# Attention step of a fused transformer kernel: the order of attend and relative products

## Chip, core and metric

The kernel runs on one core of a Trainium2 chip. The metric is the device time of one execution in microseconds (us); lower is better.

## The reference

Images are cut into patches, normalised and projected to tokens, and text tokens are joined to them: 273 positions, each with a sequence of 32 (the batch of the images), width 192. Then attention with relative positions runs over each group of 32, with 8 heads of 96, followed by a feed-forward layer; then a layer of routed experts. What the change touches is inside the attention:

```python
q = jnp.einsum('tbf,hfa->bhta', src, w_q)      # k, v alike
logits = jnp.einsum('bhqa,bhka->bhqk', q, k) / D_QKV ** 0.5
pos = _rel_pos_logits(qp, rel_emb)             # q times the relative embeddings, then skewed
logits = logits + pos
probs = jax.nn.softmax(logits, axis=-1)
o = jnp.einsum('bhqk,bhka->bhqa', probs, v)    # "attend"
attn_out = jnp.einsum('bhta,haf->tbf', o, w_o)
```

## The kernel before

After an embedding phase of some 190 us, 23 groups of 12 positions (3 tiles of 128 rows: `TILES`) go through a software pipeline, followed by an expert phase from about 1450 us on. The pipeline has `STEPS` = 23 groups and 26 steps, numbered i from 0. In step i the front part (`front`, steps 0 to 22) computes q, k, v, relative products and logits of group i; the back part (`back`, 1 to 23) does the attend products, output projection and feed-forward of group i-1; a third part (`ra`, 2 to 24) the routing rows of group i-2, a fourth (`rb`, from 3 on) the choice of experts of group i-3. `nxt` prepares group i+1.

Each engine has its own `step` function whose instructions it runs in the written order, with semaphores between engines; no planner changes it. TensorE's order in a step: `qk_proj` (12 units), `attend` and `rel_proj`, `out_proj` of tiles 0 and 1, `z_turn`, `out_proj` of tile 2, `v_proj`, `z_main`, `scores`, `x1_t`, `src_t`, `ranks`, `ffn1`, `g_turn`, `second`, `ffn2`.

`attend(s, t)` (L844) writes two PSUM banks for a tile, k = 2t and 2t+1, each with four heads. The six products of a step take the three back banks `bk` in turn (`bk_of`, `ring_back`). In `ring_back` a product waits until the use three places earlier in the ring is released, which for an attend product is

```python
if who == "att":
    pe.wait_ge(o_done, s * 6 + n + 1)
```

so k = 3, 4 and 5 wait for the first, second and third increment of `o_done`. An attend bank is read twice: ScalarE copies it to `o_hi` (`evac_back`, L1017), then VectorE subtracts to form `o_lo` (`o_lo_of`, L1463), which increments `o_done`.

`rel_proj(s, t)` is five matmuls (by `five`, L805) into one of three front banks `fr`. ScalarE copies the result to `relp` (`evac`, L1013), SP stores it to DRAM (`rel_d`, L703) and, after all three stores are issued, reads it back skewed as `pos` (L709). VectorE's `extract` (L1474) adds `pos` to the logits.

VectorE's order around the attend products is fixed as well:

```python
o_lo_of(j, 0)                  # two subtractions, k = 0, 1
if ra: z_shift(r)
if rb: choose_scores(b)        # L1371 to L1375, each waits for the one before
o_lo_of(j, 1)                  # k = 2, 3
if nxt: src_shift(n)           # L1240
if rb: choose_groups(b)        # L1360 to L1381
o_lo_of(j, 2)                  # k = 4, 5
if rb: choose_experts(b, 1 - u)
```

Of the kernel before, what the change touches and what calls it, by code (L numbers as in the profile page):

```python
# [23 lines left out]
TILES = 3  # L24
# [22 lines left out]
def wait(eng, sem, value):  # L47

    if not isinstance(value, int) or value > 0:
        eng.wait_ge(sem, value)  # L50
# [483 lines left out]
def attention_phase(nc, block, T, hs, pay, out, pre, rt, places, head, embed):  # L534
# [27 lines left out]
    with ExitStack() as ctx:  # L562
# [191 lines left out]
        def _(pe):  # L754
# [10 lines left out]
            def ring_back(i, name, k=0):  # L765

                at, p = i, PLACE[name, k]
                while True:
                    at, p = (at, p - 3) if p >= 3 else (at - 1, p - 3 + RING)
                    if isinstance(at, int) and at < 0:  # L770
                        break
                    who, n = RING_USES[p]
                    if running(at, who):
                        released(at - STAGE[who], who, n)
                        break
                return bk[:, PLACE[name, k] % 3, :]
# [55 lines left out]
            def rel_proj(s, t):  # L832
                five(ring_front(s, RELS + t)[:, :], xs(tile(t)), [r_hi[:, :], r_hi[:, :], r_lo[:, :], r_low[:, :],
                                                                  r_low[:, :]]).then_inc(front_done, 1)

            def attend(s, t):
                if t == 0:
                    pe.wait_ge(bd_done, s + 1)
                    pe.wait_ge(front_free, (s + 1) * FRONT)
                for k in (2 * t, 2 * t + 1):  # L840
                    bank = ring_back(s + 1, "att", k)
                    for q in range(4):
                        hd = 4 * (k % 2) + q
                        m = pe.matmul(bank[0:DQ, tile(q)], v[:, k // 2, DQ * hd:DQ * hd + DQ],  # L844
                                      bd[:, k // 2 * HEADS + hd, :], start=True, stop=True)
                    m.then_inc(back_done, 1)
# [109 lines left out]
            def step(i, u, front, back, nxt, ra, rb):  # L956
                nonlocal z_at
                j, n, r, b, z_at = i - 1, i + 1, i - 2, i - 3, u
                if front:
                    qk_proj(i)  # L960
                for t in range(TILES):
                    if back:
                        attend(j, t)
                    if front:
                        rel_proj(i, t)
                if back:
                    out_proj(j, (0, 1))
                if ra:
                    z_turn(r)
                if back:  # L970
                    out_proj(j, (2,))
                if front:
                    v_proj(i, range(4))
                if ra:
                    z_main(r)
                if front:
                    v_proj(i, (4, 5))
                    scores(i, 0)
                    scores(i, 1)
                if back:  # L980
                    x1_t(j)
                if nxt:
                    src_t(n)
                if rb:
                    ranks(b)
                if front:
                    scores(i, 2)
                if back:
                    ffn1(j, range(3))
                if ra:  # L990
                    g_turn(r)
                if back:
                    ffn1(j, range(3, 6))
                if ra:
                    second(r)
                if back:
                    ffn2(j)
# [12 lines left out]
        def _(act):  # L1010
# [53 lines left out]
            def step(i, u, front, back, nxt, ra, rb):  # L1064
                j, n, r = i - 1, i + 1, i - 2
                if i == 4:
                    act.dma_start(out[ROUTED:, :], T["pads"][:, 0:D]).then_inc(pad_out, 16)
                    for slot in range(NSLOT):
                        at = slot * SLOT_ROWS + EXPERTS * REGION
                        act.dma_start(pay[at:at + EXPERTS * 128, :], T["pads"][EXPERTS * 128:, :]).then_inc(pad_out, 16)  # L1070
                if front:
                    wait(act, last_in, i * 16 * UNITS)
                    for k in range(UNITS):
                        which, hd, _, _ = unit(k)
                        evac(i, 2 + k, qk[:, which, hd, :], fr[:, bank_of(2 + k), 0:ROWS])
                    if i == 0:
                        embed.over(act)
                for t in range(TILES):
                    if back:
                        for k in (2 * t, 2 * t + 1):  # L1080
                            evac_back(j, k, o_hi[:, t, 4 * (k % 2):4 * (k % 2) + 4, :],
                                      bk[0:DQ, bk_of("att", k), :].rearrange("p (h r) -> p h r", h=4))
                    if front:
                        wait(act, rel_out[t], i * 16)
                        evac(i, RELS + t, relp[:, t, :, :],
                             fr[:, bank_of(RELS + t), :].rearrange("p (h m) -> p h m", m=RELW)[:, :, 0:REL])
                if ra:
                    z_rows(r, u)
                    z_high(r)
                if i == STEPS:  # L1090
                    split(2)
                    split(3)
                if front:
                    for k in range(6):
                        if k == 4 and ra:
                            first_half(r)
                        evac(i, VS + k, v[:, k // 2, 384 * (k % 2):384 * (k % 2) + 384],
                             fr[:, bank_of(VS + k), 0:384])
                        if k == 2:

                            wait(act, acc_free, i * 6 - 3)
                            act.wait_ge(src_rows, i + 1)
                            act.activation(res[:, :, :], src[:, :, 0:D], ACT.Copy).then_inc(res_done, 1)
                        if nxt and k >= 3:
                            src_of(n, k - 3)
                elif ra:
                    first_half(r)
                if ra:
                    act.wait_ge(xg_done, r + 1)
                    act.activation(sg[:, :, :], hp[:, :, 0, :], ACT.Sigmoid, scale=ALPHA).then_inc(sg_done, 1)  # L1110
                if back:
                    evac_back(j, 6, x_hi[:, :], bk[:, bk_of("x1", 0), 0:ROWS])
                    evac_back(j, 7, x_low[:, :], bk[:, bk_of("x1", 1), 0:ROWS])
                if nxt:
                    src_hi(n)
                for c in range(DFF // 128):
                    if c == 3 and ra:
                        act.wait_ge(gt_done, r + 1)
                        wait(act, y_done, r)
                        act.activation(gT[0:INNER, :], bk[0:INNER, bk_of("gate"), 0:ROWS], ACT.Copy).then_inc(gts_done, 1)  # L1120
                    if isinstance(i, int) and i == 1 and c == 0:
                        act.wait_ge(w_done, 1)
                    if back:
                        evac_back(j, 8 + c, hT[:, c, :], bk[:, bk_of("ff1" if c < 3 else "ff1b", c % 3), 0:ROWS], ACT.Relu,
                                  bias=l1b[:, c:c + 1])
                if front:
                    act.wait_ge(sub_done, i + 1)
                    wait(act, bd_done, i)
                    act.activation(prob[:, :, :], logit[:, :, :], ACT.Exp).then_inc(exp_done, 1)
                if ra:  # L1130
                    act.wait_ge(gate_in, r + 1)
                    act.activation(score[:, :, :], lgt[:, :, :], ACT.Exp).then_inc(gate_exp, 1)
                if i == STEPS - 1:
                    split(0)
                    split(1)
                if i == STEPS:
                    for c in range(4, EXPERTS):
                        split(c)
                if i == 0:
                    act.wait_ge(c_in, 16 * (len(rt.loads) + 5))  # L1140
                    for w, k in ((rt.ws_hi, 0), (rt.ws_low, 1), (rt.ws_tail, 2)):
                        act.activation(w[:, :], raw_s[k], ACT.Copy)
                    act.activation(rt.tri[:, :], raw_tri, ACT.Copy).then_inc(hi_done, 1)
# [789 lines left out]
```

## Time and profile before

| | |
|---|---|
| median of 3 runs | 1806.36 us (1805.59 to 1807.44) |
| the profiled execution | 1809.23 us, its span 1807.3 us |
| TensorE busy | 1651.0 us, 91% |
| VectorE busy | 1246.5 us, 69% |
| ScalarE busy | 937.3 us, 52% |
| GpSimd busy | 678.2 us, 38% |
| mean granted TensorE clock | 0.96 of full speed |

Engines are written PE (TensorE matmul), PEld (its weight loads), DVE (VectorE), ACT (ScalarE), POOL (GpSimd), SPq (SyncE's DMA queue). Busy time is the time in which an engine has an instruction running. Times in a timeline count from the span's start.

### The profile page before, as it was taken

To read this page: it belongs to the slowest core of one execution; us is meant where nothing else is said; L and a number is where in the kernel's file an instruction comes from. 1 tells how busy PE (TensorE), PEld (TensorE's weight loads), DVE (VectorE), ACT (ScalarE), POOL (GpSimd) and SP (SyncE) were. 2 spreads that over 40 slices of the span, in tenths; PEclk is the share of its full clock that TensorE was granted. 3 is DMA by queue.
4 is the path that set the end of the run, shared out by engine and by line. 5 is a ranking of instruction groups with operands and counts; after the bars stand their busy time and mean duration, and the time that the engine had idled before them with its cause. 6 is when DMAs were issued, how large, how long until landed. Compare 5 with 4: busy or idle time off the path is not lost. (4 is left out here: it accounts for less than half of the span.)

```text
span 1807.3 us, 35135 instructions
## 1 busy us (share of the span) xinstructions
PE 1651.0 (91%) x11986; PEld 1587.1 (88%) x11986; DVE 1246.5 (69%) x3748; ACT 937.3 (52%) x1912; POOL 678.2 (38%) x664
## 2 busy tenths in 40 slices
PE   7999799999999999999999999999998628888885
PEld 6999689999999999999999999999998628777874
DVE  5678356777777777777777777777777746665663
ACT  1345345555555555555555655555554515554553
POOL 0345112133322233333232333323233225887787
PEclk9999899999999999999999999999999859998997
DMA  5965321242222322222222222222214235776775
GB/s 221 330 203 182 91 53 41 57 141 73 68 59 55 78 75 63 69 69 60 53 78 75 63 69 69 64 52 75 76 55 111 78 105 106 123 125 111 115 125 70
DMA packets 199830, 170.98 MB, mean 95 GB/s; under 512 B 88414, under 2 KB 186952, under 8 KB 198984
## 3 DMA queue, kind: packets, MB, share of 16 engines
q1 hardware_dynamic: 162104, 126.12, 25.7%
q0 software_dynamic: 28512, 33.33, 10.7%
q10 hardware_dynamic: 9040, 9.29, 1.7%
q8 instruction: 99, 1.62, 0.4%
q14 instruction: 75, 0.61, 0.1%
HBM read 92.32 MB, written 70.52 MB: 90 GB/s over the span
## 5 line engine op out<-in xcount | busy, mean ns | idle before, releaser
L1755 POOL DMA_INDIRECT out<-m_ys,m_pl x152 | 239.1, 1573 | 86.3 <-issue 43.3
L1013 ACT ACTIVATE qk<-fr 128x384 f32<-128x384 f32 x276 | 135.1, 492 | 140.8 <-PE fr L805 140.7
L1178 POOL DMA_INDIRECT m_pay<-pz,idx x138 | 136.8, 992 | 141.4 <-issue 137.9
L1157 POOL TENSOR_TENSOR rstd<-ve,mhalf 128x3 f32<-128x3 f32 x46 | 41.3, 898 | 390.1 <-DVE ve L115 390.1
L497 PE MATMUL acc<-wk,xb 128*128 128x194 f32 x784 | 144.4, 339 | 6.0 <-DMA xb<-in_xw 3.7
L857 PE MATMUL bk<-wo,o_hi 96*128 96x384 f32 x483 | 142.8, 359 | 0.0
L844 PEld LDWEIGHTS bk<-bd,v 128*96 128x96 f32 x1104 | 130.3, 166 | 11.3 <-DVE bd L1261 6.3
L1474 DVE SCALAR_TENSOR_TENSOR logit<-lg,pos 32x256 f32<-32x256 f32 x276 | 115.8, 420 | 35.0 <-DMA pos<-rel_d 20.5
L844 PE MATMUL bk<-bd,v 128*96 128x128 f32 x1104 | 134.3, 276 | 6.0 <-DVE bd L1261 6.0
L899 PE MATMUL bk<-lin,hT 128*128 128x192 f32 x828 | 138.4, 326 | 0.8 <-ACT hT L1017 0.8
L497 PEld LDWEIGHTS acc<-wk,xb 128*128 128x128 f32 x784 | 132.1, 195 | 7.1 <-DMA xb<-in_xw 4.1
L899 PEld LDWEIGHTS bk<-lin,hT 128*128 128x128 f32 x828 | 135.2, 190 | 1.1 <-ACT hT L1017 1.1
L856 PE MATMUL bk<-wo,o_lo 96*128 96x192 f32 x483 | 122.4, 253 | 0.0
L1463 DVE TENSOR_TENSOR o_lo<-bk,o_hi 96x512 fp32r<-96x512 f32 x138 | 94.4, 686 | 40.1 <-ACT o_hi L1017 36.3
L1017 ACT ACTIVATE hT<-bk,l1b 128x384 f32<-128x384 f32 x138 | 80.3, 582 | 73.7 <-PE bk L805 73.7
L1017 ACT ACTIVATE o_hi<-bk 96x512 fp32r<-96x512 f32 x138 | 81.9, 594 | 46.4 <-PE bk L844 46.4
L1013 ACT ACTIVATE v<-fr 128x384 f32<-128x384 f32 x138 | 67.3, 488 | 73.5 <-PE fr L805 73.5
L805 PE MATMUL fr<-s_hi,w_hi 128*128 128x384 f32 x276 | 96.9, 351 | 4.5 <-ACT qk L1013 3.5
L1642 PE MATMUL m_pm<-ident,m_pl 128*128 128x128 f32 x304 | 49.5, 288 | 55.2 <-DMA m_pl<-m_pay 54.9
L1642 PEld LDWEIGHTS m_pm<-ident,m_pl 128*128 128x128 f32 x304 | 37.6, 148 | 66.4 <-issue 27.4
L308 ACT ACTIVATE sq<-xb,cnt 128x1024 f32<-128x1024 f32 x49 | 55.8, 1145 | 75.0 <-DVE ho L445 49.2
L805 PE MATMUL fr<-s_hi,w_lo 128*128 128x384 f32 x276 | 93.4, 339 | 0.0
(312 smaller groups left out, 4911.8 us busy)
## 6 DMA issues: line engine op xcount, KB each, us to landing
xb<-in_xw SPq DMA_DIRECT2D x49, 512.0 KB, 4.1
m_pl<-m_pay SPq DMA_DIRECT2D x152, 130.0 KB, 2.5
rel_d<-relp SPq DMA_DIRECT2D x69, 252.0 KB
qk<-qk SPq DMA_DIRECT2D x276, 48.0 KB, 1.9
pos<-rel_d SPq DMA_DIRECT2D x69, 128.0 KB, 4.9
h<-hs SPq DMA_DIRECT2D x23, 288.0 KB, 3.9
hres<-hs SPq DMA_DIRECT2D x23, 288.0 KB, 3.2
out<-hres SPq DMA_DIRECT2D x23, 288.0 KB, 3.0
```

Of the source, the lines that this page charges most:

```text
L497: m = pe.matmul(acc[:, u, 0:D + 2], xb[:, u, k, :], wk[:, k, :], start=(k == 0), stop=(k == KC - 1))
L805: m = pe.matmul(out, a, b, start=(n == 0), stop=(n == 4))
L844: m = pe.matmul(bank[0:DQ, tile(q)], v[:, k // 2, DQ * hd:DQ * hd + DQ], bd[:, k // 2 * HEADS + hd, :], start=True, stop=True)
L856: pe.matmul(bank[:, 0:D], o_lo[:, t, hd, :], wo[:, hd, 0:D], start=False, stop=False)
L857: m = pe.matmul(bank[:, 0:2 * D], o_hi[:, t, hd, :], wo[:, hd, :], start=False, stop=(hd == HEADS - 1))
L899: m = pe.matmul(bank[:, 0:D], hT[:, c, tile(t)], lin2[:, c, :], start=(c == 0), stop=(c == DFF // 128 - 1))
L1013: act.activation(out, inp, func, **kw).then_inc(front_free, 1)
L1017: act.activation(out, inp, func, **kw).then_inc(back_free, 1)
L1178: pool.indirect_dma_start(pay[:, :], bass.IndirectOffsetOnAxis(ap=idx[:, t, slot:slot + 1], axis=0), pz[:, u, t, :], None).then_inc(scat, 16)
L1463: dve.tensor_tensor(o_lo[:, k // 2, h4, :], bk[0:DQ, bk_of("att", k), :].rearrange("p (h r) -> p h r", h=4), o_hi[:, k // 2, h4, :].bitcas ...
L1474: ins = dve.scalar_tensor_tensor(logit[p, t * HEADS:t * HEADS + HEADS, :], lg[p, t % 2, :].rearrange("p (h c) -> p h c", h=HEADS)[:, :, c: ...
L1755: pool.indirect_dma_start(out[:, :], bass.IndirectOffsetOnAxis(ap=pl[:, n % PL, IDX:IDX + 1].bitcast(U32), axis=0), ys[:, n % YS, :], None ...
```

## The change

In the step functions of TensorE and ScalarE the loop over tiles is split in two: the attend products (and their evacuations) of all three tiles come first, then the relative products (and theirs) of all three tiles. VectorE, GpSimd and SyncE keep their text.

```diff
@@ -961,6 +961,7 @@
                 for t in range(TILES):
                     if back:
                         attend(j, t)
+                for t in range(TILES):
                     if front:
                         rel_proj(i, t)
                 if back:
@@ -1080,6 +1081,7 @@
                         for k in (2 * t, 2 * t + 1):
                             evac_back(j, k, o_hi[:, t, 4 * (k % 2):4 * (k % 2) + 4, :],
                                       bk[0:DQ, bk_of("att", k), :].rearrange("p (h r) -> p h r", h=4))
+                for t in range(TILES):
                     if front:
                         wait(act, rel_out[t], i * 16)
                         evac(i, RELS + t, relp[:, t, :, :],
```

## Rows read from the trace of the kernel before

**Rows 1.** The page, busy time of the engines over the whole span.

```profile
PE 1651.0 (91%) x11986; PEld 1587.1 (88%) x11986; DVE 1246.5 (69%) x3748; ACT 937.3 (52%) x1912; POOL 678.2 (38%) x664
```

**Rows 2.** Busy time in one step: length, engines in the header's order, clock, DMA.

```profile
core 0: us, PE busy (x) PEld busy (x) DVE busy (x) ACT busy (x) POOL busy (x), PEclk, DMA share, GB/s
...
807.00:860.00 53.00, 52.79 (x416) 51.39 (x415) 39.91 (x121) 29.95 (x59) 16.04 (x17) 1.00 0.26 67
```

**Rows 3.** Waits of TensorE in that step: us in total, times, longest.

```profile
PE bk L805 <- DVE x_tail L1483: 0.2, 1, 0.2
```

**Rows 4.** Timeline of TensorE, step 12: start, duration, instruction, count.

```profile
817.89 1.91 PE L844 MATMUL bk<-bd,v 128*96 128x128 f32 x16
...
819.56 0.48 PE L805 MATMUL fr<-r_hi,s_hi 128*128 128x512 f32 x1
...
819.87 0.40 PE L805 MATMUL fr<-r_hi,s_lo 128*128 128x512 f32 x1
...
826.59 0.34 PE L853 MATMUL bk<-wo,o_hi 96*128 96x384 f32 x1
```

**Rows 5.** Timeline of the same stretch, ScalarE and VectorE; brackets: idle before.

```profile
819.59 0.69 DVE L1463 TENSOR_TENSOR o_lo<-bk,o_hi 96x512 fp32r<-96x512 f32 x1 [0.66 <-ACT o_hi L1017]
...
820.47 0.69 DVE L1463 TENSOR_TENSOR o_lo<-bk,o_hi 96x512 fp32r<-96x512 f32 x1 [0.19 <-ACT o_hi L1017]
...
821.99 0.18 DVE L1375 TENSOR_REDUCE gs<-s 128x12 f32<-128x24 f32 x1
...
822.56 1.49 DVE L1463 TENSOR_TENSOR o_lo<-bk,o_hi 96x512 fp32r<-96x512 f32 x2 [0.40 <-ACT o_hi L1017]
...
823.97 0.15 DVE L1240 SCALAR_TENSOR_TENSOR src_nm<-src_mv,src_rstd 128x3 f32<-128x3 f32 x1
...
825.54 1.41 DVE L1463 TENSOR_TENSOR o_lo<-bk,o_hi 96x512 fp32r<-96x512 f32 x2
...
826.85 0.59 ACT L1013 ACTIVATE relp<-fr 128x504 f32<-128x504 f32 x1 [0.62 <-PE fr L805]
```

**Rows 6.** Timeline and busy time of step 23, which has no front part.

```profile
1392.34 8.33 PE L844 MATMUL bk<-bd,v 128*96 128x128 f32 x48 [6.00 <-DVE bd L1261]
...
1398.26 0.18 DVE L1375 TENSOR_REDUCE gs<-s 128x12 f32<-128x24 f32 x1
1398.52 0.69 DVE L1463 TENSOR_TENSOR o_lo<-bk,o_hi 96x512 fp32r<-96x512 f32 x1
...
1400.43 0.42 PE L853 MATMUL bk<-wo,o_hi 96*128 96x384 f32 x1
...
1392.30:1397.00 4.70, 4.66 (x22) 4.66 (x23) 4.32 (x15) 1.18 (x2) 0.72 (x1) 0.50 0.00 0
```

**Rows 7.** Timeline around TensorE's one wait in step 12.

```profile
846.83 0.54 DVE L1483 TENSOR_TENSOR x_tail<-bk,x_low 64x384 fp32r<-64x384 f32 x1
...
847.52 0.41 PE L805 MATMUL bk<-x_hi,l_hi 128*128 128x384 f32 x1 [0.21 <-DVE x_tail L1483]
...
847.77 0.34 PE L805 MATMUL bk<-x_lo,l_hi 128*128 128x384 f32 x1
```

**Rows 8.** Timeline of step 0: first relative product, first instruction behind the third.

```profile
195.43 0.39 PE L805 MATMUL fr<-r_hi,s_hi 128*128 128x512 f32 x1
...
198.88 0.33 PE L805 MATMUL fr<-w_hi,s_hi 128*128 128x384 f32 x1
```

**Rows 9.** Timeline of step 22: first attend product, third subtraction.

```profile
1344.63 1.91 PE L844 MATMUL bk<-bd,v 128*96 128x128 f32 x16
...
1349.30 1.49 DVE L1463 TENSOR_TENSOR o_lo<-bk,o_hi 96x512 fp32r<-96x512 f32 x2
```

**Rows 10.** Timeline: stores and their reader in step 0, then in step 12.

```profile
207.64 1.82 SPq L703 DMA_DIRECT2D rel_d<-relp  x3
...
219.93 3.47 DVE L1474 SCALAR_TENSOR_TENSOR logit<-lg,pos 32x256 f32<-32x256 f32 x8 [20.48 <-DMA pos<-rel_d]
...
821.66 6.31 SPq L703 DMA_DIRECT2D rel_d<-relp  x3
...
843.37 1.72 DVE L1474 SCALAR_TENSOR_TENSOR logit<-lg,pos 32x256 f32<-32x256 f32 x4 [0.50 <-PE lg L876]
```

**Rows 11.** Busy time in a stretch of the expert phase, and its longest wait.

```profile
1544.00:1558.00 14.00, 10.95 (x71) 10.30 (x71) 8.26 (x25) 8.36 (x23) 11.87 (x8) 1.00 0.76 129
...
1554.28 0.63 PE L1642 MATMUL m_pm<-ident,m_pl 128*128 128x128 f32 x4 [1.76 <-DMA m_pl<-m_pay]
```

## The prediction

> **What bounds the kernel now.** I read the page first: TensorE is busy 91% of the span, more than any other engine [rows 1]. Then the busy time of one middle step: TensorE is busy 52.79 of 53 us, while VectorE has 39.91 and ScalarE 29.95 [rows 2]. Then TensorE's own waits in that step: one, of 0.2 us, for VectorE's `x_tail` [rows 3]. So in the 22 steps that have both a front and a back part the end is set by TensorE's stream alone. A microsecond added to it there comes out at the end, and a microsecond saved on another engine is worth nothing. The last views are the order of time on TensorE around the edit [rows 4] and on ScalarE and VectorE beside it [rows 5].
>
> In rows 4 the step's first attend product starts at 817.89; I call this zero and give all later times in the step from it. The eight products of a tile (16 matmuls) take 819.56 - 817.89 = 1.67 us, so each of the two banks takes 0.835. The three attend/relative pairs and the start of the output projection at 826.59 make 8.70, or 2.90 per pair, which leaves 1.23 for a relative product of five matmuls. In step 0 three relative products stand behind each other without attends: 15 matmuls from 195.43 to 198.88, 3.45 us, 0.23 each, 1.15 per tile [rows 8]. The odd 0.08 of 1.23 is the first interval, 819.56 to 819.87 = 0.31 in place of 0.23 [rows 4]: changing from attend to relative products costs 0.08.
>
> **What the change does to TensorE.** No instruction, transfer or wait is added or removed; only the order changes. Step 0 has no attends and step 23 no relative products, so both stay as they are. In steps 1 to 22, the two attend-to-relative changes fewer save 0.16 each step: -3.5 us in all if nothing else happened.
>
> But attend products use three banks in turn. Product bank 3 waits for the first `o_lo` subtraction, 4 for the second, 5 for the third (`o_done`, `ring_back`). Before, a relative product of 1.23 us lay between banks 1 and 2 and again between 3 and 4, and covered these waits. That cover goes. VectorE's times from zero [rows 5]:
>
> - first `o_lo` 819.59 to 820.28: ends at 2.39. Bank 3 would start at 3 x 0.835 = 2.51.
> - second: 820.47 to 821.16, ends at 3.27. Both wait for ScalarE's evacuations of banks 0 and 1, which the edit leaves where they are.
> - then VectorE runs `z_shift` and the five chained steps of `choose_scores`; the last of them starts at 821.99, 4.10. The third `o_lo` came at 822.56 only because it waited for ScalarE (0.40 idle). Now bank 2 is written without a hold by 2.51 and, as bank 0 shows (written by 0.835, subtraction from 1.70), free for the subtraction 0.87 later, at 3.37; so the chain alone holds it. Step 23 shows how it follows when nothing else holds it: the chain's last step at 1398.26, `o_lo` at 1398.52, 0.26 later [rows 6]. So it starts at 4.36 and ends at 5.05.
>
> What a release by VectorE costs TensorE is read from its only wait in the step [rows 7]: `x_tail` ends at 846.83 + 0.54 = 847.37, the matmul starts at 847.52, 0.15 later, and the next follows after 0.25, where this form takes 0.17 in full flow, 0.08 more. Together 0.23. For attend products the trace shows no such release at full clock; nothing is the lower bound (the product cannot start before the subtraction has ended), twice 0.23 the upper, and I take 0.23, since the wait is of the same kind and lies in the same step.
>
> So bank 3 starts at 2.62, bank 4 at 3.27 + 0.23 = 3.50, and bank 5, due at 4.34, at 5.05 + 0.23 = 5.28. It is over at 6.12. Then one change (0.08) and 3.45 of relative products: the output projection starts at 9.64 or 9.65, against 8.70. **That is +0.94 us for each step with `choose_scores` in it**, with the 0.16 already credited. The two small holds before bank 5 add nothing, as bank 5 waits past them.
>
> The Trainium skill ("TensorE: Matmul & The Clock Gate", section on what each phase is for) says that TensorE pulls weight loads ahead of running matmuls where a background buffer is free. By that rule a held product would have its weights ready and the 0.08 would go, 1.6 us less over all steps. The interval of 0.25 in rows 7 speaks for the slower restart after a wait.
>
> Steps 3 to 21 are 19 ordinary steps of this kind: 19 x 0.94 = 17.9. In step 22 VectorE is later against TensorE: the third `o_lo` starts at 1349.30 - 1344.63 = 4.67 and ends at 5.36, 0.31 more, so +1.25 [rows 9]. Steps 1 and 2 have no `choose_scores`: the third `o_lo` starts at 3.37 and ends at 4.06, its release with 0.23 is at 4.29, bank 5 starts when due, 4.34, and the projection at 8.70: zero. Sum: 17.9 + 1.25 = **+19.1 us**.
>
> **What stands behind this on the other engines.** Bank 5's hold also holds everything queued behind it on TensorE: three relative products, then the projection. VectorE's later `o_lo` do not bite: the fourth ends near 5.67, `src_shift` and `choose_groups` take 825.54 - 823.97 = 1.57 before the last two [rows 5], which end near 8.5, before the projection that needs the sixth. ScalarE's three `relp` evacuations come later; the last one, before done at 826.85 + 0.59, is about 0.95 later, as much as TensorE itself, so `z_rows` and `z_turn` keep their distance. Nothing later gives the time back, since VectorE and ScalarE wait for TensorE at each stage and the rest moves with it.
>
> SP's queue: the first store of `relp` was issued at 821.66, 2.10 after its product's start. Now the first product starts at 6.12, the store at 8.22 (826.1), 4.4 us later, and three stores follow each other closely. VectorE wants the first `pos` at 843.37 + 0.94 = 844.3, so 18.2 us remain. In step 0 three stores were issued together from 207.64, and VectorE, which stood waiting for them, went on at 219.93: 12.3 us [rows 10]. 5.9 us are left, and the other two tiles are wanted later still. Cost nothing; if that cover were gone, each missing microsecond would cost one per step.
>
> **Rivals.**
>
> *The holds are hidden and only the saving is left (faster).* This needs VectorE's third `o_lo` to end at 4.175 - 0.23 = 3.95, where rows 5 and 6 give 5.05; break-even is at 4.11. For it: before the change the same subtraction released nobody late. Against it: five dependent steps lie ahead of it in program order. Price: 22 x -0.16 = -3.5, 1802.9 us. Chance 7%, a little under half of that (3%) with about as much hold as saving, so no difference.
>
> *The delay is given back at `x_tail`.* If VectorE and ScalarE did not slip with TensorE, its 0.21 of idle could absorb as much: 22 x 0.21 = 4.6, leaving 1820.9. Against it: the work ahead of `x_tail` is itself released by TensorE. 5%.
>
> *The clock falls.* In step 23 TensorE had been idle for 6.00 us, and its granted clock was 0.50, the lower of its two levels (1.2 GHz), from 1392.3 to 1397.0; the six attend banks took 8.09 us in place of 5.01 [rows 6]. If each new hold did that, 20 x 3.1 = 62 more: about 1887. Against it: in the expert phase TensorE idles 1.76 us in one piece and 3.05 of 14 in all, at a granted clock of 1.00, 2.4 GHz [rows 11]. The new hold is under 1 us. 3%. The Trainium skill (same page, "A second HAM failure mode: psum-queue depth-cycling") tells of a kernel in which small idles between groups that cycle through PSUM banks made the clock swing; the pattern would be this one, and rows 11 are against it here.
>
> *The stores come too late.* If three stores and the reads took twice the 12.3 us of step 0, 24.6 - 18.2 = 6.4 us would be missing in each of 22 steps: about 1966. 3%.
>
> **The numbers.** The profiled execution took 1809.23 us with a span of 1807.3; the difference of 19.1 is added to the median 1806.36: 1825.5. Bounds: release costs nothing, 19 x 0.71 + 1.02 = 14.5, 1820.9; release costs 0.46, 19 x 1.17 + 1.48 = 23.7, 1830.1. The forecast has 82%. I widen to 1819 to 1831 for the give-back case and small errors. A difference under 0.2% (3.6 us) cannot be told from none: faster 4%, same 3%, slower 93%.
>
> **What would show it.** In the trace after, TensorE should have a wait of 0.8 to 1.1 us in 20 steps before the sixth attend bank, released by `o_lo`; waits of 0.1 before banks 3 and 4; relative products 1.15 apart; a step of 53.6 in place of the 52.7 us that lie between the attend starts of steps 12 and 22 on the mean (1344.63 - 817.89 over 10); `o_lo` directly behind `choose_scores`; a granted clock of 1.00 in the steps; steps 1, 2 and 23 unchanged. I am wrong if the wait is absent, if VectorE waits for `pos` in middle steps, or if the time between projection and next step shrinks.

## The result and the profile after

The changed kernel takes 1820.93 us (median of 6, 1819.17 to 1825.43) against 1806.43 for the kernel before (6 runs): ratio 1.0085, 95% interval 1.0071 to 1.0098, or 14.5 us slower. The profiled execution has a span of 1823.3 us against 1807.3.

TensorE's waits over the whole execution (us in total, times, longest) have one new entry of size, and the old one for `x_tail` stands beside it:

```profile
PE bk L844 <- DVE o_lo L1465: 11.0, 22, 0.7
...
PE bk L805 <- DVE x_tail L1485: 5.8, 22, 0.8
```

The timeline of step 12 on TensorE, its weight loads, ScalarE and VectorE:

```profile
824.92 4.53 PE L844 MATMUL bk<-bd,v 128*96 128x128 f32 x40
...
829.97 1.11 PE L844 MATMUL bk<-bd,v 128*96 128x128 f32 x8 [0.52 <-DVE o_lo L1465]
830.84 0.48 PE L805 MATMUL fr<-r_hi,s_hi 128*128 128x512 f32 x1
...
834.34 0.34 PE L853 MATMUL bk<-wo,o_hi 96*128 96x384 f32 x1
```

```profile
829.97 0.90 PEld L844 LDWEIGHTS bk<-bd,v 128*96 128x96 f32 x8 [0.74 <-DVE o_lo L1465]
```

```profile
825.99 0.59 ACT L1018 ACTIVATE o_hi<-bk 96x512 fp32r<-96x512 f32 x1 [0.38 <-PE bk L844]
826.86 0.59 ACT L1018 ACTIVATE o_hi<-bk 96x512 fp32r<-96x512 f32 x1 [0.28 <-PE bk L844]
827.74 0.59 ACT L1018 ACTIVATE o_hi<-bk 96x512 fp32r<-96x512 f32 x1 [0.28 <-PE bk L844]
```

```profile
826.62 0.69 DVE L1465 TENSOR_TENSOR o_lo<-bk,o_hi 96x512 fp32r<-96x512 f32 x1 [0.68 <-ACT o_hi L1018]
827.49 0.69 DVE L1465 TENSOR_TENSOR o_lo<-bk,o_hi 96x512 fp32r<-96x512 f32 x1 [0.19 <-ACT o_hi L1018]
...
829.01 0.18 DVE L1377 TENSOR_REDUCE gs<-s 128x12 f32<-128x24 f32 x1
829.23 1.28 DVE L1465 TENSOR_TENSOR o_lo<-bk,o_hi 96x512 fp32r<-96x512 f32 x2
```

Count from the first attend product, 824.92. Five banks (40 matmuls) run without a wait. The last step of `choose_scores` starts at 4.09, the third subtraction at 4.31 and, at 0.69, ends at 5.00; the sixth bank starts at 5.05. The relative products start at 5.92 and the projection at 9.42, where rows 4 have 8.70. A step, attend start to attend start, is (1359.14 - 824.92) / 10 = 53.42 us against 52.67:

```profile
1359.14 2.78 PE L844 MATMUL bk<-bd,v 128*96 128x128 f32 x24
1362.18 1.99 PE L844 MATMUL bk<-bd,v 128*96 128x128 f32 x16 [0.26 <-DVE o_lo L1465]
...
1364.51 1.11 PE L844 MATMUL bk<-bd,v 128*96 128x128 f32 x8 [0.35 <-DVE o_lo L1465]
...
1368.88 0.34 PE L853 MATMUL bk<-wo,o_hi 96*128 96x384 f32 x1
```

That is step 22, where VectorE is later; TensorE waits twice there, for the fourth and the sixth bank, and needs 9.74 instead of 8.70. (Rows 9 don't show that by themselves: 4.67 is also what rows 5 give for step 12, 822.56 - 817.89, but there VectorE waited for ScalarE, and in step 22 it didn't.) Step 1, without `choose_scores`, has no wait: the attends start at 242.63 and the projection at 251.29, 8.66:

```profile
242.63 5.40 PE L844 MATMUL bk<-bd,v 128*96 128x128 f32 x48
...
251.29 0.34 PE L853 MATMUL bk<-wo,o_hi 96*128 96x384 f32 x1
```

TensorE is busy 52.27 of 53 us in a middle step in place of 52.79 [rows 2], at an undiminished granted clock:

```profile
core 0: us, PE busy (x) PEld busy (x) DVE busy (x) ACT busy (x) POOL busy (x), PEclk, DMA share, GB/s
807.00:860.00 53.00, 52.27 (x411) 50.74 (x410) 39.10 (x120) 29.84 (x59) 15.66 (x18) 1.00 0.24 65
```

The stores of `relp` now start at 832.95, 8.03 after the step's zero, and VectorE's first use of `pos`, at 851.12, still waits for TensorE:

```profile
832.95 2.78 SPq L703 DMA_DIRECT2D rel_d<-relp  x3
```

```profile
851.12 1.72 DVE L1476 SCALAR_TENSOR_TENSOR logit<-lg,pos 32x256 f32<-32x256 f32 x4 [0.49 <-PE lg L876]
```

### The profile page after: what moved, and what is told of

Its sections match the earlier page's. It is cut to its first block and busy times, and to the rows that moved or that the text cites. A ratio compares the mean times of both kernels' runs of the same rounds, so it can differ in the third digit from the quotient of the medians.

```text
span 1823.3 us, 35135 instructions
## 1 busy us (share of the span) xinstructions
PE 1652.9 (91%) x11986; PEld 1586.8 (87%) x11986; DVE 1244.8 (68%) x3748; ACT 938.0 (51%) x1912; POOL 678.2 (37%) x664
## 5 line engine op out<-in xcount | busy, mean ns | idle before, releaser
L844 PEld LDWEIGHTS bk<-bd,v 128*96 128x96 f32 x1104 | 125.4, 165 | 22.4 <-DVE o_lo L1465 15.7
L805 PE MATMUL fr<-s_lo,w_hi 128*128 128x384 f32 x276 | 93.6, 339 | 0.0
```

Source lines behind the costliest of these rows:

```text
L805: m = pe.matmul(out, a, b, start=(n == 0), stop=(n == 4))
```

## The experiments

**Taking the cause away.** In the changed kernel, VectorE's third subtraction goes ahead of `choose_scores`:

```diff
 o_lo_of(j, 0, 1)                     # banks, no longer tiles
 if ra: z_shift(r)
+if back: o_lo_of(j, 2)
 if rb: choose_scores(b)
-if back: o_lo_of(j, 2, 3)
+if back: o_lo_of(j, 3)
```

> The changed kernel, but VectorE makes the third o_lo subtraction ahead of choose_scores instead of behind it; nothing else moves. Theory (bank 5 waits for the third o_lo, which the chained choose_scores holds back): the subtraction ends near 4.0 us after the step's first attend product, bank 5 does not wait, attend start to output projection falls from 9.42 us to about 8.66, as in step 1 of the changed kernel, and the time is that of the kernel before or a hair less, 1804 to 1807 us. Rival (the loss comes from the relative products and their stores being later, or from ScalarE's order): the step stays long and the time stays near 1821 us. Rival (the saving of 0.16 us per step for fewer switches is real): 1803 us or less.

Measured: 1807.79 us, ratio to the kernel before 1.0009 (1.0000 to 1.0018). VectorE and TensorE in step 12:

```profile
817.81 0.69 DVE L1465 TENSOR_TENSOR o_lo<-bk,o_hi 96x512 fp32r<-96x512 f32 x1
...
818.41 0.16 DVE L1373 TENSOR_REDUCE m<-score 128x3 f32<-128x24 f32 x1
```

```profile
814.36 5.40 PE L844 MATMUL bk<-bd,v 128*96 128x128 f32 x48
...
823.02 0.34 PE L853 MATMUL bk<-wo,o_hi 96*128 96x384 f32 x1
```

The subtraction ends at 817.81 + 0.69 - 814.36 = 4.14, all 48 matmuls run without a wait, and the projection starts at 8.66. In steps 3 to 21 the whole loss is gone with TensorE's and ScalarE's new order still in place. So that order itself, the later relative products and the later stores cost nothing that shows (the interval leaves room for 0.2%); and the supposed 0.16 us of saving per step is not there either: 8.66 against 8.70 is 0.04.

In step 22 about half of the loss stays:

```profile
1340.72 2.78 PE L844 MATMUL bk<-bd,v 128*96 128x128 f32 x24
1343.76 2.86 PE L844 MATMUL bk<-bd,v 128*96 128x128 f32 x24 [0.26 <-DVE o_lo L1465]
...
1349.90 0.34 PE L853 MATMUL bk<-wo,o_hi 96*128 96x384 f32 x1
```

The fourth bank waits for the first subtraction, which this edit doesn't move, and the projection starts at 9.18: 0.48 later than 8.70, once per execution. The prediction had no such wait in it.

**More of the cause.** `src_shift` and `choose_groups`, too, go ahead of the third subtraction:

```diff
 if rb: choose_scores(b)
-if back: o_lo_of(j, 2, 3)
 if nxt: src_shift(n)
 if rb: choose_groups(b)
-if back: o_lo_of(j, 4, 5)
+if back: o_lo_of(j, 2, 3, 4, 5)
```

> The changed kernel, with more of the cause: VectorE also does src_shift and choose_groups before the third o_lo subtraction. Theory: the subtraction comes 1.2 to 1.6 us later in the 20 steps that have choose_groups, bank 5 waits that much longer, and the time rises by 24 to 32 us over the changed kernel, to 1845 to 1853 us. Rival (the third subtraction is not what holds the step): no change from 1821 us.

Measured: 1861.17 us, ratio 1.0294 (1.0278 to 1.0310), some 8 us above the expected range. In step 12 the hold is as forecast, and the projection starts at 853.18 - 842.15 = 11.03, 1.61 more than in the changed kernel:

```profile
842.15 4.53 PE L844 MATMUL bk<-bd,v 128*96 128x128 f32 x40
848.78 1.11 PE L844 MATMUL bk<-bd,v 128*96 128x128 f32 x8 [2.10 <-DVE o_lo L1465]
...
853.18 0.34 PE L853 MATMUL bk<-wo,o_hi 96*128 96x384 f32 x1
```

In step 4, with the same wait, it takes 411.88 - 399.26 = 12.62:

```profile
399.26 4.53 PE L844 MATMUL bk<-bd,v 128*96 128x128 f32 x40
405.89 1.45 PE L844 MATMUL bk<-bd,v 128*96 128x128 f32 x8 [2.10 <-DVE o_lo L1465]
406.99 0.78 PE L805 MATMUL fr<-r_hi,s_hi 128*128 128x512 f32 x1
407.56 0.63 PE L805 MATMUL fr<-r_hi,s_lo 128*128 128x512 f32 x1
407.99 0.63 PE L805 MATMUL fr<-r_lo,s_hi 128*128 128x512 f32 x1
...
411.88 0.34 PE L853 MATMUL bk<-wo,o_hi 96*128 96x384 f32 x1
```

The second and third matmul of the relative products come 0.43 apart there in place of 0.23, and the busy-time rows give the mean granted clock (third number from the right) behind the wait of step 4 and of step 12:

```profile
405.90:408.00 2.10, 2.10 (x11) 1.91 (x12) 1.13 (x3) 0.59 (x1) 0.00 (x0) 0.65 0.00 0
...
848.70:853.20 4.50, 4.42 (x24) 3.79 (x25) 3.72 (x11) 1.78 (x3) 0.00 (x0) 1.00 0.01 3
```

Five of the 20 steps (3, 4, 7, 13 and 17) take 12.6 and the others 11.0 to 11.3; 5 x 1.6 = 8 us is what the expectation lacked.

**Most of the cause.** `choose_experts` goes ahead as well, which tells whether these five steps come from the length of the hold:

```diff
 if rb: choose_groups(b)
+if rb: choose_experts(b, 1 - u)
 if back: o_lo_of(j, 2, 3, 4, 5)
-if rb: choose_experts(b, 1 - u)
```

> The changed kernel with choose_experts, too, ahead of the third o_lo subtraction. In the kernel with only choose_groups ahead, TensorE idled 2.1 us at bank 5 in each of 20 steps, and in 5 of them its granted clock then fell to 0.50 and the stretch took 1.6 us longer. choose_experts takes 2.56 us. Theory (the hold costs its own length, and the clock falls more often as it gets longer): hold near 4.7 us, granted clock 0.50 behind it in most of the 20 steps, 1861 + 20 x 2.6 = 1913 plus up to 15 x 1.6 to 2.5, 1930 to 1950 us. Rival (the five slow steps had nothing to do with the length of the hold): about as many slow steps as before, near 1913 us.

Measured: 1953.38 us, ratio 1.0795 (1.0773 to 1.0817). TensorE and its clock behind the wait of step 12, then the clock in the last 1.7 us of the wait of step 4:

```profile
878.52 4.53 PE L844 MATMUL bk<-bd,v 128*96 128x128 f32 x40
887.62 2.02 PE L844 MATMUL bk<-bd,v 128*96 128x128 f32 x8 [4.58 <-DVE o_lo L1465]
...
887.70:892.00 4.30, 4.30 (x18) 3.80 (x19) 1.75 (x3) 1.19 (x2) 0.00 (x0) 0.68 0.00 0
...
409.30:411.00 1.70, 0.00 (x0) 0.00 (x0) 1.56 (x7) 0.00 (x0) 0.00 (x0) 0.50 0.00 0
```

The hold is 4.58, close to the 4.7 of the forecast. It is 2.48 longer than in `k2_late`, so without a clock change the projection would start at 11.03 + 2.48 = 13.5 from zero. All 20 steps take 14.8 to 16.4, so each loses 1.3 to 2.9 us more. In the nine steps that lose more than 2 the clock was at its lower level for at least the last 0.65 us of the wait already, as in step 4; in the others it fell within 0.6 us of the wait's end. Against `k2_late` that is 20 x 2.48 = 50 from the hold and 42 - 8 = 34 from the clock, 84 of the 92 us between the medians; the rest lies outside these 20 steps. The time is 3 us above the range; the direction and the size speak for the theory.

**One relative product as cover.** Both engines take attend 0, attend 1, relative 0, attend 2, relative 1, relative 2:

```diff
 for t in range(TILES):
     if back: attend(j, t)
+    if front and t == 1: rel_proj(i, 0)
-for t in range(TILES):
+for t in (1, 2):
     if front: rel_proj(i, t)
```

> TensorE's and ScalarE's order is attend of tiles 0 and 1, relative product 0, attend of tile 2, relative products 1 and 2; VectorE as before. Theory: banks 3 to 4 of 6 still follow each other closely, but one relative product of 1.14 us before bank 4 is enough to let the third o_lo (ready 5.0 us after the first attend product) come before bank 5 (due at 4 x 0.875 + 1.14 + 0.875 = 5.5): no wait, 1804 to 1808 us. Rival (each lost cover costs its share): about half of the loss remains, 1813 us.

Measured: 1808.13 us, ratio 1.0005 (0.9991 to 1.0019). In step 12 the projection starts at 8.68, without a wait of TensorE:

```profile
814.68 3.66 PE L844 MATMUL bk<-bd,v 128*96 128x128 f32 x32
...
819.33 1.91 PE L844 MATMUL bk<-bd,v 128*96 128x128 f32 x16
...
823.36 0.34 PE L853 MATMUL bk<-wo,o_hi 96*128 96x384 f32 x1
```

One relative product ahead of the fifth bank covers as much as the two before; the loss isn't shared out over the covers, since in these steps only the sixth bank has something to wait for. (In step 22 the wait for the fourth bank stays here too, 0.23 us.)

**ScalarE's half alone.** ScalarE takes the new order, TensorE keeps the old one.

```diff
 # TensorE
 for t in range(TILES):
     if back: attend(j, t)
-for t in range(TILES):
     if front: rel_proj(i, t)
```

> Half of the change: ScalarE evacuates all attend banks first and the relative products last, so relp, its stores and pos come later, while TensorE keeps the alternating order of before. Theory (TensorE's hold at bank 5 is the whole loss): as before, 1804 to 1808 us, with the first store of relp some 3.5 us later. Rival (the later stores and reads, or ScalarE's order, cost time): part of the 14.5 us appears, 1810 us or more.

Measured: 1808.36 us, ratio 1.0011 (0.9998 to 1.0024). With the step's first attend product at 818.77, the stores start 8.85 later, where rows 4 and 10 have 821.66 - 817.89 = 3.77:

```profile
827.62 2.17 SPq L703 DMA_DIRECT2D rel_d<-relp  x3
```

That is 5.1 us later, more than expected, and still costs nothing that this measurement can tell: half of the changed kernel's loss would be 0.4%.

**A version that beats both.** TensorE's one wait in the kernel before is for `x_tail` [rows 3, 7]. There ScalarE ran the sigmoid, with 1.28 us of table load (the load of the tables for another function), ahead of the two copies on which `x_tail` depends:

```profile
843.76 1.28 ACT L1110 ACT_TABLE_LOAD   x1
...
845.41 0.47 ACT L1017 ACTIVATE x_hi<-bk 128x384 fp32r<-128x384 f32 x1
```

The edit, first in the kernel before:

```diff
+if back: evac_back(j, 6, x_hi[:, :], ...)
+if back: evac_back(j, 7, x_low[:, :], ...)
 if ra: act.activation(sg[:, :, :], hp[:, :, 0, :], ACT.Sigmoid, scale=ALPHA)
-if back: evac_back(j, 6, x_hi[:, :], ...)
-if back: evac_back(j, 7, x_low[:, :], ...)
```

> The kernel before, with one other edit: ScalarE copies the two x1 banks (x_hi, x_low) ahead of the sigmoid (with its table load) instead of behind it. It aims at the only other wait of TensorE in a step, for x_tail. Theory: x_tail ends 0.7 us earlier, the wait of 0.2 to 0.3 us goes, and the step gets 0.2 to 0.35 us shorter: 1799 to 1802 us. Rival (the later sigmoid holds VectorE's gated product and then g_turn, or x_tail waits for VectorE and not for ScalarE): no change or slower than 1806 us.

Measured: 1804.45 us, ratio 0.9980 (0.9965 to 0.9996), a small gain, whose interval just excludes none. TensorE is busy for all of the 53 us in place of 52.79 [rows 2], and an ordinary step takes 52.38 us in place of 52.64:

```profile
807.00:860.00 53.00, 53.00 (x417) 51.65 (x416) 40.26 (x121) 30.50 (x60) 16.03 (x17) 1.00 0.26 67
```

Both together, the edit in the changed kernel with the third subtraction moved:

> The same edit in the changed kernel with the third o_lo subtraction ahead of choose_scores (which took 1807.8 us, attend start to projection 8.66 us in place of 8.70). Theory: the gain of the x_tail edit and 0.04 us per step come together, 1798 to 1802 us. Rival: the two interfere on VectorE, 1803 us or more.

Measured: 1804.41 us, ratio 0.9982 (0.9969 to 0.9995), 52.34 us a step: the two gains add up in an ordinary step, but not in the time, which is the same as with the sigmoid edit alone. Both times miss their expected ranges by 2.4 us, and 1804.41 lies where the expectation had put the interference of the two. The shorter steps, 2 to 20, save 5.3 us in the sigmoid kernel; steps 21 and 22 are longer (53.53 against 53.01 us and 48.48 against 47.71, the latter with a wait of 6.8 for `bd` in place of 6.0), which leaves 4.0 from the attend start of step 1 to that of step 23. The medians gained 2.3. What takes the rest wasn't tested; stretches outside these steps differ by some microseconds from one execution to another.

## Why the prediction was right, and which term was too large

The mechanism held at each step: a wait at the sixth bank, released by the third `o_lo`, which comes directly behind `choose_scores`; 20 steps affected, steps 1 and 2 not; nothing given back; no `pos` too late; granted clock 1.00. `k2_first` shows that this wait is the whole loss of steps 3 to 21, and `k2_late` and `k2_last` that it grows with what stands ahead of the subtraction. The signs were less exact: the idle time on record is 0.52 us, not 0.8 to 1.1 (from the moment when the bank was due, 4.37, it is 0.68), and the two waits of 0.1 for the fourth and fifth bank don't show.

The size was 19.1 forecast, 14.5 measured (15.2 between the attend starts of step 1 and step 23 in the two profiles). The measured time is that of the lower bound, which had stood for a release that costs nothing. That it lay in the range is in part luck, since a release does cost something and two other terms were too large as well. By terms, in an ordinary step, where 0.94 was forecast and 0.72 measured (the two rows give what one attend matmul takes on record, min/median/max in ns, after the change, and the end of `bd` in step 23 before it):

```profile
L844 PE MATMUL bk<-bd,v x1104: 272/273/528, 242.6 to 1415.6; 128*96 128x128 f32 x184
```

```profile
1388.37 3.92 DVE L1261 STREAM_TRANSPOSE bd<-logit 32x768 f32<-32x768 f32 x4
```

- Release of TensorE: 0.23 forecast, 0.15 until the product starts and 0.08 of slower restart, from `x_tail` in rows 7. Measured: the subtraction ends at 5.00 and the product starts at 5.05, so 0.05 in place of 0.15. The restart was right. One such matmul is on record for 0.27 us; the 40 free ones start (4.53 - 0.27) / 39 = 0.109 apart, eight of them would take 7 x 0.109 + 0.27 = 1.03, and the eight behind the wait take 1.11, 0.08 more. **The 0.15 is the term that was mis-sized most**: 0.10 of the 0.22 us. It was taken over from another form (128x384 behind a 128-column load) with a second wait ahead of it; which of the two makes the difference wasn't tested. The trace of the kernel before had a release of the right form: in step 23 `bd` ends at 1388.37 + 3.92 = 1392.29, and the first attend product starts at 1392.34, 0.05 later [rows 6].
- The Trainium skill ("TensorE: Matmul & The Clock Gate", "Step-by-step: what each phase is for") has weight loads pulled ahead of running matmuls. I had inferred from it that a held product might have its weights ready and the 0.08 would go. It doesn't: the weight load, behind the same wait in program order, starts at 829.97 as well, and the 0.08 is there.
- From the start of the sixth bank to the projection, without any restart, the sum had 0.835 + 0.08 + 3.45 = 4.365. `k2_first` has 8.66 - 5 x 0.873 = 4.29: 0.07 less.
- The third subtraction ended 0.05 earlier, 0.22 behind the chain's last step in place of 0.26. Together 0.10 + 0.07 + 0.05 = 0.22.
- The saving of 0.16 for two changes of kind fewer was a misreading of rows 4. A bank takes 8 x 0.109 = 0.87, and ScalarE's copies start 0.87 apart, so two banks take 1.75 and not 1.67: the first relative matmul is recorded early, and the missing 0.08 stood in my sum as the price of a change. Step 1 after and `k2_first` show 0.04 for both changes together. In the affected steps the 0.16 drops out, as their end hangs on VectorE and not on when TensorE could have come; what is left of the misreading there is the 0.07 above. The two small waits came of both errors: with 0.873 a bank and 0.05 a release, the fourth and fifth bank are due (2.62, 3.49) after their releases (2.44, 3.31).
- Step 22: +1.25 forecast, 9.74 - 8.70 = +1.04 measured, with a wait at the fourth bank too. Step 23, said to be unchanged, took 7.74 instead of 8.09; TensorE runs partly at the lower clock there.

So 19 x 0.72 + 1.04 = 14.7. One step (15) waited 0.75 instead of 0.52. Its third subtraction is late in the kernel before as well (5.02 from zero in place of 4.67); why was not tested.

The fallen rivals: hidden holds (waits of 0.5 us are there), give-back at `x_tail` (5.8 us in 22 waits before and after), stores (`act_only`), and the clock, for this length of hold.

## What to carry to other kernels

When products rotate through a few banks, a change of order on the producing engine is costed from the engine that frees the banks: list its instructions in program order up to the one that releases the bank, and compare the end with the moment when the producer comes round. Only the bank with the latest release counts, one piece of unrelated work before it can cover everything, and moving the releasing instruction ahead of a chain that nobody awaits does the same. The price of a release should come from a wait of the same instruction form, and the pace of a group from starts within the group, not from where another kind begins.

## What the runs showed of the hardware

Longer waits of TensorE cost more than their length, short ones didn't. Waits of 0.52 us, one in each step of 53 us, left the granted clock at 1.00. Waits of 2.10 us were followed by a fall of the clock to its lower level, 1.2 GHz, in 5 of 20 steps, for 1.6 us more each; with waits of 4.58 us it fell in all 20, during the wait or right behind it, for 1.3 to 2.9 us more. Steps with equal waits and equal work differed, so it isn't the length of the wait alone that decides. The Trainium skill ("TensorE: Matmul & The Clock Gate", "A second HAM failure mode: psum-queue depth-cycling") tells of a kernel that swings between the two levels through frequent small idles between groups that cycle through PSUM banks. With one idle of 0.52 us per step the trace shows no such swing; with one of 2.10 us it does in some steps. More frequent small idles were not run.

A release by VectorE reached a waiting attend product after 0.05 us, and the product waiting for `x_tail` after 0.15 us. Behind both, the second matmul started 0.08 us later than the pace in full flow.

The start that the trace records for a matmul behind another kind can be ahead of the pace by 0.08 us (rows 4: 1.67 us for 16 matmuls that start 0.109 apart, 1.75), with no gain behind it; the spacing of the copies that follow, 0.87 per bank, gives the true pace.
